# An adaLN block of linear attention and a quantised product: the fp8 product on GpSimd, the block maxima in PSUM, other orders of the slots, and unread products on TensorE

**Trace summary.** How to read it: one execution, slowest core, us unless ns; L and a number is a source line. 1 busy time by engine, 2 the same in 40 slices (tenths; PEclk the granted TensorE clock), 3 DMA queues, 4 the chain that set the end, 5 groups by cost and what they waited for, 6 DMA issues and landing times. The chain is left out here.

```text
span 405.9 us, 7914 instructions
## 1 busy us (share of the span) xinstructions
PE 352.7 (87%) x2282; PEld 312.6 (77%) x2282; DVE 339.2 (84%) x1046; ACT 294.4 (73%) x621; POOL 260.2 (64%) x233
## 2 busy tenths in 40 slices
PE   4589788889999999999999989999999998964554
PEld 3346687779888898899888978898889887854444
DVE  2579555788999899998999879999999999878773
ACT  3367777878888888898888878888988885634241
POOL 5222735376778677867786865866786687765461
PEclk9999899999999999999999999999999999989866
DMA  7800020121111311131113111221113000300011
GB/s 191 329 1 2 5 79 26 28 104 28 52 54 52 131 53 53 52 132 55 52 54 130 43 41 48 66 107 34 57 62 116 27 27 26 132 26 26 27 52 52
DMA packets 13029, 26.73 MB, mean 66 GB/s; under 512 B 1680, under 2 KB 3256, under 8 KB 12992
## 3 DMA queue, kind: packets, MB, share of 16 engines
q1 hardware_dynamic: 11776, 25.23, 18.5%
q10 hardware_dynamic: 1088, 1.05, 0.9%
q0 software_dynamic: 128, 0.03, 0.1%
HBM read 17.87 MB, written 8.44 MB: 65 GB/s over the span
## 5 line engine op out<-in xcount | busy, mean ns | idle before, releaser
L392 POOL TENSOR_TENSOR h_lo<-h,h_hi 128x512 fp32r<-128x512 f32 x32 | 41.3, 1290 | 79.8 <-ACT h_hi L556 79.8
L865 PE MATMUL b_g<-xn,kn 128*128 128x257 f32 x256 | 63.6, 391 | 1.2 <-POOL kn L400 1.2
L821 PE MATMUL b_y<-m_sb,q_t 128*128 128x256 f32 x232 | 59.7, 380 | 0.0
L821 PE MATMUL b_k<-w_hi,h_hi 128*128 128x256 f32 x128 | 40.8, 318 | 17.2 <-POOL h_lo L392 17.1
L865 PEld LDWEIGHTS b_g<-xn,kn 128*128 128x128 f32 x256 | 47.0, 193 | 8.1 <-POOL kn L400 1.6
L516 ACT ACTIVATE late<-late,shift,rstd 128x256 f32<-128x256 f32 x64 | 34.9, 593 | 24.8 <-DVE shift L1152 24.8
L434 POOL TENSOR_TENSOR late<-t,scale 128x512 f32<-128x512 fp8e4 x32 | 33.5, 1048 | 27.4 <-DVE t L1256 27.4
L821 PE MATMUL b_f<-wg_hi,xd_hi 128*128 128x256 f32 x128 | 40.0, 312 | 4.5 <-DVE xd_lo L1262 4.5
L419 POOL TENSOR_TENSOR late<-late,bc 128x512 f32<-128x512 f32 x32 | 40.9, 1280 | 4.0 <-ACT late L516 3.9
L821 PEld LDWEIGHTS b_k<-w_hi,h_hi 128*128 128x128 f32 x128 | 24.9, 194 | 23.9 <-POOL h_lo L392 20.2
L546 ACT ACTIVATE h<-b_tr,cs 128x256 f32<-128x256 f32 x64 | 32.7, 563 | 14.4 <-PE b_tr L838 14.4
(11 more groups left out here) (164 smaller groups left out, 1088.7 us busy)
## 6 DMA issues: line engine op xcount, KB each, us to landing
xin<-in_L_attn_x_dram SPq DMA_DIRECT2D x32, 256.0 KB, 2.9
out_dram<-late SPq DMA_DIRECT2D x32, 256.0 KB, 2.0
bc<-bc_rows SPq DMA_DIRECT2D x8, 768.0 KB, 4.2
late<-in_L_wmod_dram SPq DMA_DIRECT2D x1, 1024.0 KB, 10.0
late<-in_L_wmod_dram SPq DMA_DIRECT2D x1, 512.0 KB, 4.6
w_in<-in_L_attn_Wk_dram ACTq DMA_DIRECT2D x1, 256.0 KB, 2.9
w_in<-in_L_attn_Wq_dram ACTq DMA_DIRECT2D x1, 256.0 KB, 5.0
w_in<-in_L_attn_Wv_dram ACTq DMA_DIRECT2D x1, 256.0 KB, 8.1
```

The lines of the kernel that those rows point to most:

```text
L392: g.tensor_tensor(h_lo[:, r % 4], h[:, r % RING], h_hi[:, r % 4].bitcast(F32), ALU.subtract).then_inc(S["lo_ready"], 1)
L821: return mm(dst, lhs, rhs, start=False, stop=last, is_transpose=is_transpose, skip_group_check=True)
L865: last = mm(b_g[m][:, 0:D + 1], kn[:, r % 2, t, m * P:(m + 1) * P], xn[:, r % 4, t], start=(r % PPB == 0 and t == 0), stop=(r % PPB == PPB ...
```

**Starting point.**

| | before |
|---|---|
| time, median of 3 | 407.79 us (407.26 to 412.42) |
| the profiled execution, time / span | 407.67 / 405.9 us |
| mean granted TensorE clock | 0.97 |
| busy: PE, DVE, ACT, POOL | 352.7, 339.2, 294.4, 260.2 us |

**Task.**

```python
mod = (_silu(c) @ wmod).reshape(8, 6, 1, 256)
sa, ca, ga, sb, cb, gb = (mod[:, n] for n in range(6))
ga = (2 * (ga >= 0) - 1) * maximum(abs(ga), 0.25)          # the same for gb
h = layernorm(x) * (1 + ca) + sa
q, k = elu(heads(h @ Wq + bq)) + 1, elu(heads(h @ Wk + bk)) + 1
v = heads(h @ Wv + bv)
k = k / sqrt(sum(k * k, -1) + 1e-6)
attn = (q @ k^T) @ v                                       # no softmax
y = h + (attn @ Wo + bo)
x = x + ga * (layernorm(y) * gamma + beta)
h = layernorm(x) * (1 + cb) + sb
# rows of h and of the weight in blocks of 32: scale = max|block| / 7.5,
# each value / scale put on the fp6 grid, then times the scale again
x = x + gb * (dequantised(h) @ dequantised(weight)^T + bias)
```

**Modification.** It has five parts. `quantised`, the product of h2 with the inverse scales written as fp8, goes from VectorE to GpSimd, directly ahead of `dequantised`; `inv` moves from PSUM to two buffers in SBUF. `amax` moves from SBUF to PSUM. `run` gets two more slot functions, so that the first 4 slots (`start`) and the drain slots from the sixth on (`end`) have orders of their own. All orders are new, and so are lags on every engine. `keep_clock(n)` puts n products of 512 columns, which nothing reads, into a bank that is no longer in use.

```diff
+        inv = sb("inv", [P, 2, PAIR * NBLK])
-        inv = b_s[:, 64:64 + PAIR * NBLK]
+        amax = b_s[:, 96:96 + PAIR * NBLK]
...
+        START, LAST = 4, 5
+        def run(engine, start, first, slot, last, end, drain):
             for s in range(PEELED):
                 n = s % UNROLL
+                (start if s < START else first)(Slot(s - n, (s - n) // PPB, n, lambda lag, s=s: s >= lag))
...
             for n in range(drain):
+                (last if n < LAST else end)(Slot(NPAIR, BATCH, n, lambda lag, n=n: n < lag))
...
@@ GpSimd
+            def quantised(at):
+                p, r = at.p, at.r
+                pool.wait_ge(S["inv_ready"], p + 1)
+                if reused(p, 1):
+                    pool.wait_ge(S["xd_ready"], p)
+                pool.sem_inc(wait_carrier, 1)
+                g.tensor_tensor(blocks(t8[:]), blocks(h2[:]), inv[:, r % 2].unsqueeze(2).to_broadcast([P, PAIR * NBLK, QBLOCK]),
+                                ALU.mult, saturate=False).then_inc(S["t8_ready"], 1)
...
             def slot(s):
-                s.pair(normalised_k, 3)
-                s.per_batch(gated_weight, 7)
-                s.pair(dequantised, 10)
-                s.pair(h2_scaled, 9)
-                s.pair(x_plus_shift, 7)
-                s.per_batch(gated_weight_low, 9)
-                s.pair(h2_shifted, 9)
-                s.pair(h_low, 1)
+                s.pair(h_low, 1)
+                s.pair(quantised, 9)
+                s.pair(dequantised, 9)
+                s.pair(h2_scaled, 8)
+                s.pair(normalised_k, 2)
+                s.pair(h2_shifted, 8)
+                s.pair(x_plus_shift, 5)
+                s.per_batch(gated_weight_low, 9)
+                s.per_batch(gated_weight, 7)
...
@@ TensorE
+            def keep_clock(n):
+                pe.wait_ge(S["m_ready"], BATCH)
+                for _ in range(n):
+                    mm(b_g0[:], ident_r[:], w_hi[:, 0], start=True, stop=True)
...
             def slot(s):
-                s.pair(project_f, 12)
-                s.per_batch(kv_product, 8)
-                s.pair(project_q, 5)
-                s.per_batch(m_product, 8)
-                s.pair(project_k, 3)
-                s.pair(accumulate_g, 4)
-                s.pair(transpose_xd, 11)
-                s.pair(project_y, 8)
-                s.per_batch(transpose_g, 7)
-                s.pair(transpose_x, 2)
+                s.pair(project_k, 4)
+                s.per_batch(m_product, 9)
+                s.pair(transpose_xd, 12)
+                s.pair(project_y, 9)
+                s.pair(transpose_x, 3)
+                s.pair(accumulate_g, 5)
+                s.pair(project_q, 5)
+                s.per_batch(transpose_g, 8)
+                s.pair(project_f, 12)
+                s.per_batch(kv_product, 8)
...
+            def end_slot(s):
+                s.pair(transpose_xd, 12)
+                s.per_batch(m_product, 9)
+                s.pair(transpose_x, 3)
+                s.pair(project_y, 9)
+                if s.n > LAST + 3:
+                    keep_clock(8)
+                s.per_batch(kv_product, 8)
+                s.pair(project_q, 5)
+                s.pair(project_f, 12)
+                keep_clock(8)
+                s.per_batch(transpose_g, 8)
+                s.pair(project_k, 4)
+                s.pair(accumulate_g, 5)
+            run(pe, start_slot, first_slot, slot, slot, end_slot, 12)
...
@@ VectorE: x_moments, y_moments and x1_moments also wait for the shifts of the chain before
+                dve.wait_ge(S["shift_ready"], p + C_Y)
...
             def slot(s):
-                s.pair(make_x1, 8)
-                s.pair(make_res, 11)
-                s.pair(x1_stats, 8)
-                s.pair(elu_k, 2)
-                s.pair(elu_q, 4)
-                s.pair(x1_moments, 8)
-                s.pair(xd_low, 10)
-                s.pair(x_stats, 0)
-                s.pair(k_sums, 2)
-                s.per_batch(k_selected, 6)
-                s.pair(y_stats, 7)
-                s.pair(x_moments, 0)
-                s.pair(y_moments, 7)
-                s.chain(add_eps, 0)
-                s.pair(block_max, 9)
-                s.per_batch(kv_masked, 6)
-                s.chain(refine, 0)
-                s.pair(scales, 9)
-                s.chain(refine_again, 0)
-                s.chain(roots, 0)
-                s.pair(inverses, 9)
-                s.chain(shifts, 0)
-                s.pair(gained, 7)
-                s.pair(quantised, 9)
+                s.pair(xd_low, 11)
+                s.pair(elu_k, 3)
+                s.pair(x_moments, 1)
+                s.pair(y_stats, 8)
+                s.pair(block_max, 10)
+                s.pair(k_sums, 3)
+                s.pair(y_moments, 8)
+                s.pair(scales, 10)
+                s.chain(add_eps, 1)
+                s.pair(inverses, 10)
+                s.pair(x_stats, 0)
+                s.chain(refine, 1)
+                s.per_batch(k_selected, 7)
+                s.pair(gained, 8)
+                s.chain(refine_again, 1)
+                s.chain(roots, 1)
+                s.chain(shifts, 1)
+                s.pair(make_x1, 8)
+                s.per_batch(kv_masked, 7)
+                s.pair(make_res, 11)
+                s.pair(x1_stats, 8)
+                s.pair(elu_q, 4)
+                s.pair(x1_moments, 8)
```

More of the change, by code:

```diff
@@ L316, in load_rows, with slot @@
                              ).then_inc(bc_loaded[bb], 16)
+            def slot(s):
+                s.per_batch(load_rows, 7)
+                s.pair(load_x, 0)
+                s.pair(store, 11)
             def first_slot(s):
@@ L322, in first_slot @@
                 s.pair(store, 11)
[L324 to L329, removed]
+            run(sp, slot, first_slot, slot, slot, slot, 11)
             for k in range(2):
@@ L476, in last_slot, with first_slot @@
-            def last_slot(s):
-                s.pair(normalised_k, 3)
-                s.per_batch(gated_weight, 7)
[L479 to L482, removed]
+                s.pair(dequantised, 9)
+                s.pair(h2_shifted, 8)
+                s.pair(normalised_k, 2)
+            def first_slot(s):
+                s.pair(h_low, 1)
+                s.pair(quantised, 9)
+                s.pair(dequantised, 9)
+                s.pair(h2_scaled, 8)
+                s.pair(normalised_k, 2)
+                s.pair(h2_shifted, 8)
+                s.per_batch(gated_weight, 7)
+                s.per_batch(gated_weight_low, 9)
+                s.once(dequantise_weight, 6)
+                s.pair(x_plus_shift, 5)
@@ new lines, in last_slot @@
+            def last_slot(s):
+                s.per_batch(gated_weight_low, 9)
+                s.per_batch(gated_weight, 7)
+                s.pair(quantised, 9)
+                s.pair(h_low, 1)
+                s.pair(dequantised, 9)
+                s.pair(normalised_k, 2)
+                s.pair(h2_scaled, 8)
+                s.pair(h2_shifted, 8)
+                s.pair(x_plus_shift, 5)
+            def end_slot(s):
+                s.pair(normalised_k, 2)
+                s.pair(quantised, 9)
+                s.per_batch(gated_weight, 7)
+                s.pair(dequantised, 9)
+                s.pair(h2_scaled, 8)
+                s.pair(h2_shifted, 8)
+                s.pair(x_plus_shift, 5)
+                s.per_batch(gated_weight_low, 9)
@@ L676, in gated_weight_high, with slot @@
                 a.activation(wg_hi[:, bb], w_gb[:], ACT.Copy).then_inc(S["wg_hi_ready"], 1)
[L678 to L684, removed]
+            def slot(s):
+                s.per_batch(g_copied, 6)
                 s.pair(h_high, 1)
                 s.chain(logs, 0)
+                s.per_batch(columns, 0)
@@ new lines, in slot, with start_slot @@
+                s.pair(k_squared, 1)
+                s.pair(make_h, 0)
+                s.pair(seed_f, 9)
+            def start_slot(s):
+                s.pair(seed_y, 6)
+                s.pair(xd_high, 9)
+                s.pair(h_high, 1)
+                s.once(high_weights, 0)
+                s.chain(logs, 0)
+                s.per_batch(columns, 0)
+                s.pair(normalised_x1, 8)
+                s.chain(guesses, 0)
+                s.per_batch(copy_m, 6)
+                s.pair(exp_q, 3)
+                s.pair(seed_k, 1)
+                s.per_batch(g_copied, 6)
@@ L701, in slot, with first_slot @@
[L701 to L704, removed]
+                s.pair(make_h, 0)
+                s.pair(k_squared, 1)
+            def first_slot(s):
+                s.per_batch(g_copied, 6)
+                s.per_batch(columns, 0)
+                s.pair(h_high, 1)
                 s.per_batch(g_transposed, 6)
-                s.pair(make_h, 1)
-                s.pair(h_high, 1)
                 s.chain(logs, 0)
@@ L711, in slot, with last_slot, end_slot @@
                 s.per_batch(gated_weight_high, 8)
+                s.pair(exp_q, 3)
+                s.pair(normalised_x1, 8)
```

(163 more changed lines are left out.)

142 lines of the change are left out of this document (53 added, 89 removed).

**Predicted.** The prediction took TensorE, busy 95.31 of 100 us, as the loop's limit and latency as the end's. From 407.8 us it took 7 for the loop, 3 for the drain and 2 for the start: 395.8, given as 396 us, range 386 to 405.

**After the run.** Faster: a run takes 3.2% less time than it did.

The changed kernel takes 396.12 us (median of 4, 395.16 to 397.67), against 409.28 us for the kernel before on the same chips (median of 4). The ratio is 0.9675, with a 95% interval of 0.9596 to 0.9755: it is faster.

The account below looks back on a forecast made before the run.

Parts of the forecast that it names:

- The loop: 7 us forecast: Loop, 80 to 340 us: project_k's wait for h_lo goes and work closes up on TensorE, 7 us gained.
- GpSimd was put at 83 of 100 us: Loop: GpSimd, busy 73.00 of 100 us, takes over the fp8 product and still fits at about 83.
- 3.1% of 260 us: Loop: 3.1 of 100 us waiting for h_lo, over roughly 260 us, would be 8 us; 7 were counted.
- The step that failed: Loop: G, q and f between transpose_x and project_k give h_hi and h_lo about 1.9 us more, ending the wait; 7 us.
- The drain: a net gain of 3 us forecast: End of kernel: 4 us from the clock and 1 us from the order, against 2 us for the longer chain.
- The clock term: Drain: filling TensorE's waits, where its granted clock is 0.86 then 0.59, wins back 0.7 us a product, some 4 us.
- 2 us of loss from the longer serial chain: Drain: the fp8 product on GpSimd adds about 0.34 us to each of some six pairs.
- 1 us of gain from the orders: Drain: the new order gains 1 us more, besides the filled waits.
- The start: 2 us forecast: First slots: own orders may give 2 us, as TensorE idles about 20 of the first 80 us.
- The rival: Loop: GpSimd and VectorE wait for one another, 0.6 us a slot; fillers delay products; 418 us. Slower by over 2%: chance 0.07.

**Why the prediction came out right in sum, and where its steps were wrong.**

**The main cause.** In the kernel before, TensorE's k product waited for h_lo, a subtraction on GpSimd, in most slots: 3.1 us in 100, and 10.4 us from the first pair's y to the 25th's. An ordinary slot was one closed chain of 9.75 us: transpose_x, h, h_hi, h_lo, k product, G, transpose_xd, y, transpose_x. In the changed kernel G, q and f lie between transpose_x and the k product, and that wait is gone; an ordinary slot takes 9.1 to 9.5 us, and TensorE is busy 97.8 of 100 us instead of 95.3. All its idle time from the first y to the 25th falls from 12.5 to 6.3 us, as new, shorter waits take the place of the old one, and the stretch from 252.1 to 243.0 us, 9.1 of the 10.0 us of span. Some 2 of the 9.1 us are something else: a halt of VectorE of 1.93 us at the second pass of its loop, which the changed kernel's trace doesn't have.

That the chain, and not VectorE's full queue, set the old slot is shown: with two of the statistics left out, 0.7 us less on VectorE a pair, the old kernel kept its slot of 9.7 us. How the gain divides between the parts of the change is not shown, as none gives it alone. With TensorE's new loop order alone the old kernel went from 410.75 to 441.05 us, with the fp8 product moved to GpSimd alone to 425.23 us; with that product back on VectorE the changed kernel went from 396.12 to 418.96 us. No run has the change without TensorE's new order, so that its order is needed is read from the waits and not tested.

**The loop: 7 us forecast, 9.1 measured.** The forecast named the wait of the k product for h_lo, said that G, q and f would now cover it, and saw TensorE become the limit: that wait is gone. GpSimd was put at 83 of 100 us and has 84.4. The forecast took 3.1% of 260 us for it. The wait was larger ahead of the stretch that it was read from: 5.7 us in the 82.8 us from the first y to the 9th. And the 1.5 us that TensorE idled from 200 to 300 us behind VectorE's halt stood in no term.

**The step that failed: the gain was worked out from TensorE's order alone.** The 7 us came from the place of G, q and f in TensorE's queue, and what the order costs the other engines and what VectorE's relief brings had no term. The order alone cost 30 us: ScalarE and VectorE in their old orders waited 3 us for G in each slot with a batch's work. The relief was worth little before the change: the old kernel with two statistics left out took 406.28 against 408.3 us, and nearly all that its trace is shorter in the loop is VectorE's halt. In the new orders time on VectorE counts: with one unread 128x512 product a loop slot added on VectorE, the changed kernel took 402.05 us, 5.9 us more. But that product took 17.6 us in 16 slots, and not 16 times 0.67 us, and made GpSimd's instructions 8.0 us longer as well, so the 5.9 us are no price of VectorE's load alone.

**The maxima in PSUM were left out of the forecast.** Put back to SBUF alone, they brought the changed kernel to 398.76 us, 2.6 us more, which is within the intervals. In the old kernel with the maxima taken one step earlier, their place in PSUM was worth 6.0 us (414.4 to 408.44 us); 1.7 us of it fell, by the traces, in a part where no scale is computed yet. The trace of before had it in sight, in a 128x16 operation with a median of 0.60 us.

**The drain: a net gain of 3 us forecast, 1.1 measured.** The clock term was right: 4 us forecast for filling TensorE's waits, 3.3 us measured by leaving the unread products out (399.43 us), 4.4 us by the drain of the two traces (66.5 against 62.1 us), with the granted clock at 0.89, 0.84 and 0.51 where it is 1.00 with them, and y products of 3.1 to 3.9 us instead of 2.2. TensorE's clock has two levels, 1.2 and 2.4 GHz, and it fell in these runs where TensorE idled between the pairs of the drain. The Trainium skill, "TensorE: Matmul & The Clock Gate", Part 1, states that the gate follows how busy the array has been; these traces agree. Mis-sized was the other side. The forecast had 2 us of loss from the longer serial chain and 1 us of gain from the orders, net 1 us of loss; the drain without the unread products is 3.1 us longer than the old one (66.5 against 63.4 us). What in the new orders and the moved product makes it so was not taken apart.

**The start: 2 us forecast, none measured.** The first y begins at 66.4 us, and before the change at 66.3. In the runs with the new order of the start it lay between 64.2 and 68.4 us, in those with the old one between 64.7 and 66.4.

**The rival** had GpSimd and VectorE waiting for one another once a slot. In the changed kernel that did not happen: from the first y to the 25th the rows of GpSimd that wait for the inverse scales come to at most 6.8 us in 6 slots, and TensorE's matmuls waited only 1.4 us for dequantised rows. In the old kernel with the product moved alone, TensorE's weight loads did wait for the late dequantised rows, 6.1 us in 100, and the ordinary slot grew to about 10.2 us.

So that 396 us was met so closely is partly luck, as the terms cancel: 2.1 us too little for the loop, 2 us too much for the start and 1.9 us too much for the drain, so that the span fell by 10.0 us where 12 were forecast. The medians lie 13.2 us apart, as the kernel before had 409.28 us in the comparison and not 407.8, and as the profiled execution of the changed kernel, at 397.67 us, was the slowest of its four.

**What to carry to other kernels.**

In a pipeline of slots over several engines, follow one slot from an instruction back to its next occurrence: if each step starts when the one before it ends, that closed chain is the slot, however busy an engine on it looks. An order on one engine is good only with the orders of the others; changed by itself, even the right one cost 7%. Test relief of an engine by adding work to the fast version, too: taking 0.7 us a pair from the slow one moved 0.6%, while a product added to the fast one cost 1.5%. Then look at how long the added instruction and its neighbours take: the one here took a median of 1.15 us instead of 0.67 us and lengthened GpSimd's, so it tested more than it was meant to. And look for single halts before a gain in the loop is divided by its slots.

**What the runs showed of the hardware.**

A tiny VectorE operation from SBUF to SBUF can wait inside its own duration for GpSimd. The scale of 128x16 takes 0.17 us alone, and up to 1.2 us when a GpSimd instruction runs at its start; at 203.88 us of the kernel before it took 0.47 us and ended at 204.35, 0.03 us after h_lo, which had run from 203.03 to 204.32. With its input in PSUM it took 0.16 to 0.18 us in all 32 pairs. No row of the waits shows this, as the engine counts as busy. The Trainium skill, "SBUF — State Buffer", section "Who interferes with whom", states that `tensor_scalar` can enter a mode with two ports, which shares a locked pair of ports with GpSimd, and the Trainium skill, "VectorE: DVE Perf Modes", section "Why PSUM operands drop a tier", that a PSUM operand keeps an operation out of it; these traces agree in both (up to 1.2 us with the input in SBUF, at most 0.18 us with it in PSUM).

The same holds for a large product with both inputs in SBUF: 128x512 took 0.68 us with the inverse scales in PSUM, and up to 1.72 us with them in SBUF, in 13 of 32 pairs, always with h_lo running on GpSimd, and ended 0.54 to 0.56 us after it. It goes the other way, too: a GpSimd product of 128x512, 1.28 us, took 1.72 us when a VectorE product with both inputs in SBUF had begun before it. The Trainium skill, "SBUF — State Buffer", section "Who interferes with whom", states that an operation with two SBUF inputs contends with a GpSimd instruction that reads SBUF; the traces agree.

The branch at the end of the loop's first pass took 2.9 us in VectorE's queue in the kernel before, and VectorE stood idle for 1.93 us by it. In the traces of all eleven kernels here that branch of VectorE takes either 0.32 us (five kernels, the changed one among them) or 2.8 to 4.4 us (six), and the same branch on the other engines 0.3 to 0.4 us. What decides it no run shows; leaving two statistics out of the old kernel was enough to bring it from 2.87 to 0.32 us.
